# Taps as broadcast rows, and another order of dt, z and y in a state-space and mixture-of-experts kernel

### Which function is being tuned?

```python
def attn(u):                                # u: 8 x 1024 x 128, f32
    x = silu(depthwise_conv3_same(u @ Win + b_in, convw, convb))
    dt = softplus(x @ Wdt + bdt)
    Bm, Cm = x @ Wb + bb, x @ Wc + bc       # 16 states each
    h_t = exp(dt_t * A) * h_(t-1) + dt_t * Bm_t * x_t
    y_t = sum_n h_t[n] * Cm_t[n]
    z = silu(u @ Wg + bg)
    return (y * z) @ Wout + bout
x = layernorm(u + attn(u))
# 8 experts, the best 2 of each token, hidden width 341
out = layernorm(x + sum_of_chosen_experts(gate * (silu(x @ W1) * (x @ W2)) @ W3))
```

### What was edited?

The three taps are read as one row of 384 values, broadcast to all partitions by a transfer, and one VectorE product makes `win_tap` (a host-side layout stores convw both ways); the diagonal matrices and the TensorE product that spread them are gone. `Win` and the taps are loaded on ScalarE's queue, the silu table is loaded first, and the small copies to `ones_r` and `bout_r` go ahead of the first silu. In batch 0 the B and C projection goes first, into `ps_b[1]`, then dt; relu moves to VectorE; z of batch 0 is projected into `ps_y` behind two broadcasts of B, and its silu is at step 4. The second u is loaded early. In every batch but the last y of the batch before is copied out ahead of the silu of x, and the projection of z is made of one half at step 4 and one half at step 5, behind that step's broadcast. The low parts are 18 pieces of at most 512 columns instead of 16 of at most 546, spread over batches 0, 1 and 2.

```diff
--- before.py
+++ after.py
@@ -155,7 +155,7 @@
         ones_r = sb("ones_r", [2 * TWO, P], F32R)
         x1_t = yz
         y_t = yz
-        tap_diag = prod[:, 2, 0:taps * P].rearrange("p (k m) -> p k m", k=taps)
+        tap_rows = prod[:, 2, 0:taps * P]
         bout_v = state[0:2 * TWO, RING - 1, 0:HALF]
         wgate_t = sb("wgate_t", [P, E])
         row_sum = sb("row_sum", [P, NT])
@@ -279,7 +279,7 @@
         root_step, mix_ln = sem("root_step"), sem("mix_ln")
         mix_ready = [sem(f"mix_ready{i}") for i in range(B)]
         ut_in, ut_ready = sem("ut_in"), sem("ut_ready")
-        diag_ready, tap_in, tap_ready = sem("diag_ready"), sem("tap_in"), sem("tap_ready")
+        taps_loaded, tap_ready = sem("taps_loaded"), sem("tap_ready")
         edge_step, edge_ready = sem("edge_step"), sem("edge_ready")
         x_in, xs_ready = sem("x_in"), sem("xs_ready")
         z_in, z_ready = sem("z_in"), sem("z_ready")
@@ -307,7 +307,9 @@
         col = lambda v: v.rearrange("(p o) -> p o", o=1)
         row = lambda v: v.rearrange("(o p) -> o p", o=1)
 
-        first_loads = [(win[:], Win), (b_in_c[:], col(b_in)), (wg[:], Wg), (bg_c[:], col(bg)), (cw[:], convw), (cb[:], col(convb))]
+        tap_loads = [(win[:], Win), (tap_rows, convw[1:2, :].broadcast_to([P, taps * P]))]
+        first_loads = [(b_in_c[:], col(b_in)), (cw[:], convw[0:1, :].rearrange("o (p k) -> (o p) k", k=taps)), (cb[:], col(convb)),
+                       (bg_c[:], col(bg)), (wg[:], Wg)]
         act_loads = ([(wdt[:], Wdt), (bdt_c[:], col(bdt))]
                      + [(wbc[:].rearrange("p (i k n) -> p i k n", i=2, k=2)[:, :, k, :], w.unsqueeze(1).broadcast_to([P, 2, N]))
                         for k, w in enumerate((Wb, Wc))]
@@ -352,11 +354,12 @@
         EARLY = len(NORMAL_AT)
 
 
-        LOWS = [(k, c, w) for k, w in ((0, EH // 5), (1, EH // 5), (2, HALF)) for c in range(0, (EH, EH, E * HP)[k], w)]
-        LOW_AT = [(0, n) for n in range(5, 11)] + [(1, n) for n in range(11)]
-        assert len(LOWS) <= len(LOW_AT) and EH % 5 == 0
+        PIECE = 456
+        LOWS = [(k, c, min(w, n - c)) for k, w, n in ((0, PIECE, EH), (1, PIECE, EH), (2, HALF, E * HP)) for c in range(0, n, w)]
+        LOW_AT = [(0, n) for n in (5, 6, 7, 8, 14, 15)] + [(b, n) for b in (1, 2) for n in (1, 2, 5, 7, 14, 15)]
+        assert len(LOWS) <= len(LOW_AT) and EH % 2 == 0 and PIECE % 2 == 0
         low_part = lambda i: (raw1[:], raw2[:], raw3[:].rearrange("p k d -> p (k d)"))[LOWS[i][0]][:, LOWS[i][1]:LOWS[i][1] + LOWS[i][2]]
-        low_stage = lambda i: x1_row[1 + i % 2][:].rearrange("p n d -> p (n d)")[:, 0:LOWS[i][2]].bitcast(F32R)
+        low_stage = lambda i: x1_row[2][:].rearrange("p n d -> p (n d)")[:, i % 2 * NT * DW // 2:i % 2 * NT * DW // 2 + LOWS[i][2]].bitcast(F32R)
 
         SPLIT_AT = {9: (0, 1), 10: (2, 3), 11: (4, 5), 12: (6, 7), 13: (8,), 14: (9, 10), 15: (11,)}
         KEY = 8
@@ -375,6 +378,10 @@
         def bank(b):
 
             return ps_y if b == LAST else ps_s
+
+        def bc_bank(b):
+
+            return ps_s if b else ps_b[1]
 
         def rank_bank(b):
 
@@ -413,6 +420,8 @@
             sp.wait_ge(const_ready, CLEARED)
             for dst, src in sp_loads:
                 sp.dma_start(dst, src).then_inc(w_loaded, 16)
+            sp.wait_ge(ut_in, 1)
+            sp.dma_start(u_in[:], u_v[1]).then_inc(u_loaded, 16)
 
             def save_c(b, par):
 
@@ -439,7 +448,7 @@
             def body(b, par, first, last):
                 for n in range(N):
                     load_c(b, par, n)
-                    if n == 0 and not last:
+                    if n == 0 and not first and not last:
 
                         wait(sp, ut_in, b + 1)
                         sp.dma_start(u_in[:], u_v[b + 1]).then_inc(u_loaded, 16)
@@ -676,11 +685,6 @@
                 if part != 0:
                     ins.then_inc(done, 1)
 
-            def make_taps():
-                wait(pe, diag_ready, taps)
-                nc.tensor.matmul(ps_b[0][:, 0:taps * P], ones[:], tap_diag.rearrange("p k m -> p (k m)"),
-                                 start=True, stop=True).then_inc(tap_in, 1)
-
             def project_x(b, pieces=range(2 * taps)):
                 wait(pe, ut_ready, b + 1)
                 for i in pieces:
@@ -694,15 +698,22 @@
                 wait(pe, xs_ready, b + 1)
                 project(ps_s, wg[:], u_t, z_in, part)
 
+            def project_first_z():
+                wait(pe, wgate_ready, 1)
+                project(ps_y, wg[:], u_t, z_in, None)
+
             def project_dt(b, part=None):
                 wait(pe, xs_ready, b + 1)
-                wait(pe, z_ready, b + 1)
+                if b:
+                    wait(pe, z_ready, b + 1)
                 project(ps_s, wdt[:], xs, dt_in, part)
 
             def project_bc(b, part=None):
-                wait(pe, dtabs_ready, b + 1)
-                wait(pe, dtrelu_ready, b + 1)
-                project(ps_s[0:4 * N], wbc[:], xs, bc_in, part)
+                wait(pe, xs_ready, b + 1)
+                if b:
+                    wait(pe, dtabs_ready, b + 1)
+                    wait(pe, dtrelu_ready, b + 1)
+                project(bc_bank(b)[0:4 * N], wbc[:], xs, bc_in, part)
 
             def project_out(b, part=None):
                 wait(pe, yz_ready, b + 1)
@@ -719,6 +730,8 @@
                 if n == 0:
 
                     wait(pe, yt_ready, b)
+                    if b == 0:
+                        pe.wait_ge(z_ready, 1)
                 for j in range(NT):
                     ins = nc.tensor.matmul(ps_y[:, j * P:(j + 1) * P], prod[:, n % RING, j * P:(j + 1) * P], ident[:],
                                            is_transpose=True, start=n == 0 and j % (HALF // P) == 0, stop=n == N - 1,
@@ -765,20 +778,23 @@
             pe.wait_ge(const_ready, IDENT)
             transpose_u(0)
             pe.wait_ge(const_ready, CLEARED)
-            make_taps()
-            pe.wait_ge(tap_ready, taps)
+            pe.wait_ge(tap_ready, 1)
             project_x(0)
-            project_z(0)
             pe.wait_ge(w_loaded, WEIGHTS)
+            project_bc(0)
             nc.tensor.transpose(ps_y[:, 0:E], wgate[:], ident[0:E, 0:E]).then_inc(wgate_in, 1)
             project_dt(0)
-            project_bc(0)
             pe.wait_ge(pick_ready, 1)
-            pe.wait_ge(wgate_ready, 1)
 
             def body(b, par, first, last):
                 for n in range(N):
-                    broadcast_b(b, par, n)
+                    if not (first and n == 1):
+                        broadcast_b(b, par, n)
+                    if first and n == 0:
+                        broadcast_b(b, par, 1)
+                        project_first_z()
+                    if not last and n == 5:
+                        project_z(b + 1, 1)
                     if n >= LAG:
                         add_state(b, n - LAG)
                     elif not first:
@@ -786,7 +802,10 @@
 
                     if not last:
                         if n == 0:
-                            if b < 2:
+                            if b == 0:
+                                wait(pe, dtabs_ready, 1)
+                                wait(pe, dtrelu_ready, 1)
+                            elif b == 1:
                                 wait(pe, bcval_ready, b + 1)
                             else:
                                 wait(pe, logit_ready, b - 1)
@@ -794,7 +813,7 @@
                         if n in (1, 2, 3):
                             project_x(b + 1, range(2 * n - 2, 2 * n))
                         if n == 4:
-                            project_z(b + 1)
+                            project_z(b + 1, 0)
                         if n == 8:
                             if not first:
                                 wait(pe, res_ready, b)
@@ -952,9 +971,9 @@
             def silu_z(b):
                 wait(act, z_in, b + 1)
                 wait(act, yz_ready, b - ROWS + 1)
-                nc.scalar.activation(z[b % ROWS][:], ps_s[:], ACT.Silu, bias=bg_c[:]).then_inc(z_ready, 1)
-                act.preload_act_table_set(EXP_LN)
-
+                nc.scalar.activation(z[b % ROWS][:], (ps_s if b else ps_y)[:], ACT.Silu, bias=bg_c[:]).then_inc(z_ready, 1)
+                if b:
+                    act.preload_act_table_set(EXP_LN)
 
             def abs_dt(b):
                 wait(act, dt_in, b + 1)
@@ -977,7 +996,7 @@
                 wait(act, bc_in, b + 1)
                 wait(act, bclo_ready, b)
                 wait(act, c_saved, b * 16)
-                nc.scalar.activation(bc_val[:], ps_s[0:4 * N, :], ACT.Identity, bias=bbc_c[:]).then_inc(bcval_ready, 1)
+                nc.scalar.activation(bc_val[:], bc_bank(b)[0:4 * N, :], ACT.Identity, bias=bbc_c[:]).then_inc(bcval_ready, 1)
 
             def round_bc(b, par):
                 wait(act, bcval_ready, b + 1)
@@ -1091,7 +1110,9 @@
                 wait(act, logit_in, b)
```

(44 more changed lines are left out.)

### Where does the old version spend its time?

One profiled execution on the slowest core, in us unless ns is written; L12 is line 12 of the kernel. 1 busy time (PEld: TensorE's weight loads), 2 busy tenths in 40 slices (PEclk: granted clock), 3 DMA queues, 4 the chain that ended last, 5 costly groups with the idle time before them and its releaser, 6 DMA issues.

```text
span 946.1 us, 15423 instructions
## 1 busy us (share of the span) xinstructions
PE 780.2 (82%) x4275; PEld 604.6 (64%) x4275; DVE 809.4 (86%) x1342; ACT 528.5 (56%) x1148; POOL 686.7 (73%) x596
## 2 busy tenths in 40 slices
PE   5587887977987987978879578999998999999950
PEld 2244445655555556546537457999998999998940
DVE  1399979889999999899899996799698777889877
ACT  2566459349367475665574266555554555545745
POOL 3069877556789888888888587688888887898630
PEclk9677787697786895995985565999999999999975
DMA  1375435435456455456457383222327423433345
GB/s 36 130 305 159 156 114 160 150 131 177 144 159 189 156 169 176 151 154 189 149 158 251 124 260 98 66 77 80 95 78 225 124 80 111 153 106 105 82 142 169
DMA packets 97393, 135.73 MB, mean 143 GB/s; under 512 B 11472, under 2 KB 73568, under 8 KB 96480
## 3 DMA queue, kind: packets, MB, share of 16 engines
q1 hardware_dynamic: 85584, 112.49, 38.0%
q0 software_dynamic: 8704, 17.97, 5.6%
q10 hardware_dynamic: 3024, 4.29, 1.5%
HBM read 106.72 MB, written 28.00 MB: 142 GB/s over the span
## 4 chain that ended last, share of the span: by engine, by line
PE 41%; ACT 16%; POOL 14%; DVE 13%; issue 12%; DMA 3%; POOLq 0%; DVEq 0%; ACTq 0%
PE ps_y L723 7%; POOL prod L598 6%; PE ps_b L744 4%; PE ps_s L675 4%; PE ps_b L855 4%; DVE state L1281 3%; ACT decay L996 3%; PE ps_s L893 3%; PE ps_s L688 3%; PE ps_b L857 3%; PE ps_b L883 3%; PE ps_b L856 3%; POOL y_rows L633 3%; PE ps_s L895 2%; PE ps_s L756 2%
## 5 line engine op out<-in xcount | busy, mean ns | idle before, releaser
L598 POOL TENSOR_TENSOR prod<-state,c_all 128x1024 f32<-128x1024 f32 x128 | 315.1, 2462 | 139.7 <-DVE state L1281 129.9
L1281 DVE TENSOR_TENSOR_SCAN state<-decay,ps_b 128x1024 f32<-128x1024 f32 x128 | 292.3, 2283 | 3.1
L723 PE MATMUL ps_y<-ident,prod 128*128 128x128 f32 x1024 | 175.7, 327 | 13.6 <-ACT yz L1087 13.6
L723 PEld LDWEIGHTS ps_y<-ident,prod 128*128 128x128 f32 x1024 | 139.7, 168 | 70.7 <-issue 63.6
L633 POOL DMA_INDIRECT y_rows<-y_slot,y_row x144 | 150.0, 1041 | 45.9 <-DVE y_slot L1559 28.0
L1272 DVE TENSOR_TENSOR ps_b<-dtx,ps_b 128x1024 f32<-128x1024 f32 x128 | 156.1, 1220 | 31.0 <-PE ps_b L744 30.2
L996 ACT ACTIVATE decay<-dt,a_dn 128x1024 f32<-128x1024 f32 x128 | 142.3, 1141 | 31.7 <-DVE state L1281 30.4
L744 PE MATMUL ps_b<-bc_split,pick 64*128 64x512 f32 x256 | 115.1, 536 | 44.9 <-DVE state L1281 40.8
L576 POOL DMA_INDIRECT x_sorted<-x_row,place x128 | 130.8, 1022 | 29.2 <-issue 27.8
L1182 ACT ACTIVATE act<-ps_b 128x341 f32<-128x341 f32 x144 | 65.7, 456 | 145.6 <-PE ps_b L857 144.4
L855 PE MATMUL ps_b<-w_hi,x_hi 128*128 x288 | 112.1, 389 | 10.3 <-DVE x_lo L1543 9.6
(11 more groups left out here) (204 smaller groups left out, 1309.9 us busy)
## 6 DMA issues: line engine op xcount, KB each, us to landing
c_all<-c_rows SPq DMA_DIRECT2D x128, 512.0 KB, 3.8
x_slot<-x_sorted SPq DMA_DIRECT2D x144, 65.0 KB
y_two<-y_rows SPq DMA_DIRECT2D x8, 1024.0 KB, 5.9
u_in<-in_L_attn_u_dram SPq DMA_DIRECT2D x8, 512.0 KB, 7.3
u_res<-in_L_attn_u_dram SPq DMA_DIRECT2D x8, 512.0 KB, 5.9
x_rows<-x_row SPq DMA_DIRECT2D x8, 512.0 KB, 3.8
out_dram<-x SPq DMA_DIRECT2D x8, 512.0 KB
raw<-in_L_ffn_W_dram SPq DMA_DIRECT2D x2, 1365.0 KB, 11.2
```

The lines of the kernel that those rows point to most:

```text
L598: nc.gpsimd.tensor_tensor(prod[:, n % RING, :], state[:, n % RING, :], c_all[:, n % C_RING, :], ALU.mult).then_inc(prod_ready, 1)
L723: ins = nc.tensor.matmul(ps_y[:, j * P:(j + 1) * P], prod[:, n % RING, j * P:(j + 1) * P], ident[:], is_transpose=True, start=n == 0 and j ...
L1281: nc.vector.tensor_tensor_scan(state[:, n % RING, :], decay[:, n % RING, :], ps_b[n % 2][:], 0.0, ALU.mult, ALU.add).then_inc(state_ready, 1)
```

### What were the times without the change?

| what | value |
|---|---|
| median of 3 runs | 945.21 us (944.78 to 952.2) |
| the profiled execution, its own time | 947.98 us |
| its span in the profile | 946.1 us |
| busy: TensorE / VectorE / ScalarE / GpSimd | 82% / 86% / 56% / 73% |
| mean granted TensorE clock of the profiled execution | 0.837 |
| VectorE busy from 0 to 45 us | 11.79 us |
| VectorE busy from 100 to 155 us | 48.53 us |
| VectorE busy from 210 to 265 us | 53.60 us |
| transposed u of batch 0 copied into `u_pad` | 7.36 to 8.37 us |
| first scan begins | 42.34 us |

### What happened to the run time?

Faster: a run takes 2.9% less time than it did.

The changed kernel took 922.99 us in the median of four executions (917.32 to 932.38), the kernel before 947.13 us in the median of four beside it. The ratio is 0.9708, with a 95% interval of 0.967 to 0.9746: 2.9% faster, some 28 us. The execution that was profiled is the slowest of the four, 932.38 us, so its trace shows the gains and, in three batches, what takes part of them back.

The account below looks back on a forecast made before the run. One dependent chain was to bound the kernel before the first scan, mostly VectorE after it. 945.2 - 3.0 - 8.4 - 3 - 10 = 920.8, with an allowance 922 us; 913 to 932 in 8 of 10 cases.

Parts of the forecast that it names:

- The projection of x was to begin 3.0 us earlier: Start of batch 0: u in place at 8.4 us, the taps there by then, instead of a begin at 11.38; 3.0 us less.
- What remains from the x projection to the sum of dt: Before the first scan: silu, bc, dt and three ScalarE passes remain, 10.5 us of 18.9; 8.4 us less.
- The second broadcast of B ahead of other TensorE work: First steps of batch 0: this order on TensorE was to give about 3 us.
- y first and half of z behind the broadcast of B: Steady batches: VectorE's 5.15 us wait in batch 1 falls to 1; half the remaining waits saved over the scan phase, 10 us.
- The low parts were put at 1 us, paid back later: Scan phase: thinner low parts bring perhaps 1 us and pay it back in batch 2.
- The other side: Seven batches: ScalarE waits at step 4, step 6's decay some 4 us late; weight loads delay C rows; ends at 950 us.
- a new wait somewhere: Allowance at no named place, raising the forecast from 920.8 to 922 us.

### Why was the prediction right, and where a step of it missed?

The prediction said 922 us and the kernel took 922.99. That the two are 1 us apart is partly luck: executions of the changed kernel lay between 917 and 932 us, and terms that were too small at the start were set off by a loss that nothing in the forecast described. The main cause is the shorter chain ahead of the first scan, which begins at 29.27 us instead of 42.34; with the new start alone, its steps 0 and 1 included, the kernel took 932.05 us where before took 950.03, a ratio of 0.9827 (16 us by the ratio, 18 by these medians). The second is the place of the copy of y, the result of the batch before, ahead of the silu of x: with it behind that silu again, and all else new, the kernel took 931.71 us (ratio 0.9814 against 0.9708, 10 us).

- **The projection of x was to begin 3.0 us earlier.** It began 2.5 us earlier, at 8.88 instead of 11.38 us. u was there at 8.38, the scaled weights at 8.8: their product over 384 columns, one short operation in the forecast, took 2.35 us, twice the 1.22 us of such products over 1024 columns. It ran beside a GpSimd operation that reads and writes `prod` from 4.22 to 8.36 us; no run tests that this made it slow.
- **What remains from the x projection to the sum of dt was put at 10.5 us.** It was 9.0 (16.52 to 25.49). The dt projection was taken at the low clock's 3.8 us and took 1.98: the granted clock was 0.96 over the first 45 us against 0.84 before. With what is hidden now (z, relu, the table load) the sum of dt came 13.1 us earlier, where 11.4 were forecast; this gain is the term that was sized too small.
- **The second broadcast of B ahead of other TensorE work was to give 3 us.** Steps 0 and 1 of batch 0 went from 5.63 and 4.65 to 3.45 and 3.44 us: 3.4 us.
- **In batches 1 to 6, y first and half of z behind the broadcast of B were to free VectorE, 10 us in all.** The size holds roughly: 10 us are lost with y put back, and these two edits alone in the kernel before gave 14 (933.37 us, ratio 0.9848). But half of the mechanism is wrong. z's projection in two halves gives nothing that can be measured: with it in one piece again the kernel took 915.59 us (ratio 0.9679, interval 0.9621 to 0.9737, which overlaps the 0.967 to 0.9746 of the whole change), and step 4 had the same 3.44 us in batch 1 and 3.56 or 3.57 in the others. Once y is out early, z's four passes last 2.0 us and the broadcast behind them is done 1.6 us before VectorE wants it. Before, they took 3.62 us and began late, after a 4.44 us pause of TensorE that y's late copy made. The error was to read z's passes as a cost of their own where they were late and slow because of the pause: with y late again z's first two passes took 1.91 us, with y early 1.12. The forecast also said that y was copied behind both silus; it stood behind that of x alone.
- **The low parts were put at 1 us, paid back later.** Neither was shown. With the old places put back the kernel took 922.06 us, no measurable difference, though one operation in batch 0 went from 1.20 to 4.35 us.
- **The other side named a new wait of ScalarE for z's second half.** It exists (2.93 us in batch 1 ahead of the silu of z, against 2.08 with z in one piece) and delays nothing: step 6 is 3.44 us long.
- **What no step named** is the giving back at steps 8 to 13, for which the forecast had only its 1 us "for a new wait somewhere". In the profiled execution of the changed kernel batches 2, 4 and 6 were about 7 us longer than batches 3 and 5, each with the projections of dt and of B and C at the low clock (granted clock 0.50 from 320 to 330 us; 3.78 and 3.40 us in batch 4 against 1.98 and 1.90 in batch 5). With these projections made longer at the full clock, so that B and C ended 12.35 us after dt began (13.2 in batch 4, 7.8 in batch 5), every batch from 2 on took 71 to 73 us and the kernel 951.83 us.
- **Whether the change itself invites these long batches stays open.** Of batches with B and C slow as well, the profiled executions show three in the changed kernel, one each with z in one piece, with y behind the silu and with the low parts in their old places, and none in the kernel before, with the new start alone or with the new order of y and z alone. These are single executions. What sets off the low clock at that place was not found either: the pause before the projection of dt was 2.31 us where the clock had fallen and 2.32 where it had not.

The Trainium skill ("SBUF — State Buffer", "SBUF: two separate sides") says that a VectorE operation with both inputs in SBUF and a GpSimd operation that reads SBUF hold a shared pair of ports against each other for their whole length. The trace agrees: of the sum of dt and the product on GpSimd that overlap in the changed kernel, the later one is the longer, 3.25 us instead of 2.36.

```profile
69.39 1.20 DVE L1276 TENSOR_TENSOR dt<-dt_relu,dt_abs 128x1024 f32<-128x1024 f32 x1
...
69.55 3.25 POOL L607 TENSOR_TENSOR prod<-state,c_all 128x1024 f32<-128x1024 f32 x1 [1.07 <-DVE state L1307]
```

### What carries over to other kernels?

When an engine stalls in front of a group of operations, ask first which of them waits for another engine: the copy that releases a bank, put one place earlier, gave 10 us, while splitting the longest operation behind it gave nothing measurable. A chain that runs ahead of the pipeline with nothing beside it is worth its full length at the end of the kernel, so move everything out of it that only shares an engine or a bank with it. Where batches of one execution differ, list the length of each step: a pattern that comes in some batches and not in others has a cause of its own, which can be tested by making the suspected operation longer. List it for every kernel, too: only that shows whether the change invites the pattern.

### What did the runs show of the hardware that was not expected?

- A VectorE operation can be held up past two GpSimd operations in a row. The sum of dt, 1.2 us alone, took 4.35, 4.34 and 4.32 us in three kernels when it began 0.4 us after a GpSimd subtraction: it ended 1.1 us after the product that GpSimd had started meanwhile.
- The low clock comes at different batches from kernel to kernel. Where it met the projection of dt alone (3.56 us, B and C 1.93) the batch was 66.02 us long; where it met that of B and C as well (3.78 and 3.40 us) it was 71.84. Executions of one kernel differ by as much: with z in one piece three took 915.07 to 915.75 us and one 924.46.
